# A rank search with its table laid out as 128 rows of 196 slots, where it was 112 rows of 224

## The chip, the core and the metric

The kernel runs on one core of a Trainium2 chip. Its metric is the device time of one execution in microseconds. The core has five engines that run their own instruction streams and meet at semaphores: TensorE (PE in the profile; PEld is its weight load), VectorE (DVE), ScalarE (ACT), GpSimd (POOL) and SyncE (SP, which here only issues DMAs).

## What is computed

The reference chains four graph layers over 50,000 nodes of 128 float32 features and 25,000 edges, whose arrays `src` and `dst` hold node numbers; `dst` is sorted. After each layer the input is added back and every row is normalised.

```
x = layernorm(x + sage_two_convolutions(x, edges))
x = layernorm(x + attention_over_three_relations(x, edges, edge_type))
x = layernorm(x + gcn(x, edges))                 # weights by degree
x = layernorm(x + gine_with_edge_features(x, edge_attr, edges))
```

Each layer gathers the rows of the nodes in `src`, sums them by `dst`, and multiplies by small weights. A node that is no edge's `dst` gets nothing from its neighbours, so for most nodes all layers are row-wise.

## The kernel before

The kernel is written engine by engine; phases follow one another with a full meeting of all engines between them: `prepare` (weights folded, index arrays loaded), `index_stage`, `first_pass`, `sage`, `gat_messages`, `attention`, `gat_combine` (its tiles are named `gb_...`), `gcn` and `last_layer`.

`first_pass` runs two streams side by side, 98 groups each. The "n" stream takes 512 nodes at a time through everything that a node without neighbours needs: load `X`, turn it (PE), two products with `wr1` and `wr2` (line 1057 and 1062), ReLUs on ACT (line 1113), `add_y` (DVE, line 1150), the product with `pair_mix` (PE, line 1045), and three normalisations, whose sums of squares are ACT's (lines 880, 883) and whose scalings are DVE's (lines 889, 1156, 1166, 1175, 1181, 1186). It stores four tables. The "e" stream takes 256 edges at a time: POOL gathers `XS` and `XD` by indirect DMA (line 966), PE turns and multiplies them, DVE sums by segment (line 1193) and joins (lines 1200, 1208), and SP keeps `XD` in `x_own` and stores `HR`.

The e stream also finds for each of 256 source nodes whether it is some edge's `dst`, and the place of its last edge in sorted order: the rank search. `prepare` lays `dst` out as a table of `NR` rows with `SLOTS` entries each and makes `rank_steps` (`NR` x `SLOTS`+1, the step of each slot from row to row) and `rank_from` (one threshold per row). `slot_f` holds the numbers of the slots, on all 128 partitions. For each group of 256 edges:

- `load_asked` (SP, line 1004) spreads 256 source numbers to the `NR` partitions of `ASK`, one copy for each;
- `step` (POOL, line 977) compares them with `rank_from` and writes `STEP`, zeros and ones;
- `rank` (PE, line 1099) multiplies two halves of `STEP` with `rank_steps` into one PSUM bank, `SLOTS`+1 columns for each half: what is left is, for each asked node, the row of the table in which it must lie;
- `match` (DVE, line 1217) compares these `SLOTS` values with the asked number, multiplies by `slot_f` and adds up along the row, twice for each group, and copies the counts of rows (line 1220).

The order of the work is written by hand, as a list of (stream, lag, stage) for each engine; each engine works through its list once for a step, in order. DVE's list is

```
run(dve, ("n", 3, scale_x1), ("n", 3, scale_y2), ("n", 2, add_y), ("e", 3, join), ("e", 1, total), ("n", 4, scale_x3), ("e", 2, match), ("n", 3, scale_x2), ("n", 3, add_y3),
    ("e", 1, add_bias))
```

POOL's list is the two gathers and `step`; PE has `rank` third, after two turns and before `mul_h1`; SP's has `load_asked` between the load of `X` and the five stores, and `keep` last. POOL's second gather waits until the `XD` of two groups before is stored (`kept`). PE's `rank` waits for `stepped`, and for `matched` of the group before. A step loop runs two groups for each turn.

Of the kernel before, what the change touches and what calls it, by code (L numbers as in the profile page):

```python
# [32 lines left out]
TINY = 1.0e-30  # L33
LN_EPS = 1e-5
BN_EPS = 1e-3
SLOTS = 224
TAIL_FIRST = 49 * 512


# [136 lines left out]
def rank_rows(raws, dst, E, rows):  # L176

    loads = []
    for p in range(rows):
        start, skip = (p - 1) * SLOTS, SLOTS if p == 0 else 0  # L180
        n = min(E - start, 2 * SLOTS + 1) - skip
        if 0 < p and n == 2 * SLOTS + 1:
            continue
        if n > 0:
            loads.append((raws[p:p + 1, skip:skip + n],
                          dst[start + skip:start + skip + n].rearrange("(a n) -> a n", a=1)))
    whole = (E - 1) // SLOTS - 1
    near = dst[0:whole * SLOTS].rearrange("(p n) -> p n", n=SLOTS)
    after = dst[SLOTS:(whole + 1) * SLOTS].rearrange("(p n) -> p n", n=SLOTS)
    loads += [(raws[1:whole + 1, 0:SLOTS], near), (raws[1:whole + 1, SLOTS:2 * SLOTS], after),  # L190
# [2245 lines left out]
```

## Time and profile before

| | us |
|---|---|
| median of 3 runs | 2627.25 (2625.13 to 2634.06) |
| the profiled execution, its time | 2630.13 |
| its span, first to last instruction | 2628.4 |
| mean granted TensorE clock | 0.936 |

The profile is of one execution. The span is what the trace covers; 1.7 us of that execution's time lie around it. Lines such as L1217 are lines of the kernel; tiles are named as in the program, without buffer numbers, so `dn_HIT` is both buffers of `HIT`.

### The profile page before, as it was taken

The numbers are of one execution on the slowest core, as the hardware profiler recorded it, in microseconds if no ns is written. First come the engines' busy times: TensorE is split into PE (matmuls) and PEld (weight loads), VectorE is DVE, ScalarE is ACT, GpSimd is POOL, SyncE is SP. The second block draws the span as 40 slices with busy tenths as digits, with TensorE's granted clock in tenths as the row PEclk, the third lists the DMA queues.
The fourth block names the chain that finished last, engine by engine and source line by source line (L and its number), as shares of the span: only waits on it lengthen the run. The fifth ranks groups of instructions, "written<-read, shape, count | busy, mean of one in ns | idle before, by whom it ended". The sixth has DMA issues, their size and how long they took to land. (4 is left out here: it accounts for less than half of the span.)

```text
span 2628.4 us, 61062 instructions
## 1 busy us (share of the span) xinstructions
PE 2102.5 (80%) x12354; PEld 1602.1 (61%) x12452; DVE 2022.4 (77%) x5260; ACT 1821.0 (69%) x6996; POOL 1638.9 (62%) x1705
## 2 busy tenths in 40 slices
PE   0589999999999688868999249979997888798872
PEld 0266666666666577755555148868886565566651
DVE  6779999999999577767999878859998343477762
ACT  0379999999999477765555016549897666677762
POOL 1076777776777577727777013358784777647786
PEclk9599999999999799988999659989999999989997
DMA  1068888888788688855555009977776888754441
GB/s 38 1 207 263 263 267 265 267 263 264 254 267 272 182 242 238 236 172 134 148 144 140 16 24 304 327 210 235 233 233 198 239 250 257 229 145 123 125 120 40
DMA packets 645099, 514.94 MB, mean 196 GB/s; under 512 B 88315, under 2 KB 529010, under 8 KB 644996
## 3 DMA queue, kind: packets, MB, share of 16 engines
q1 hardware_dynamic: 600658, 426.24, 52.5%
q0 software_dynamic: 43904, 87.26, 12.7%
q10 hardware_dynamic: 462, 0.60, 0.1%
q8 instruction: 28, 0.46, 0.1%
q14 instruction: 47, 0.39, 0.1%
HBM read 259.32 MB, written 256.90 MB: 196 GB/s over the span
## 5 line engine op out<-in xcount | busy, mean ns | idle before, releaser
L2188 POOL DMA_INDIRECT out<-gi_OUT,gi_now x196 | 233.8, 1193 | 93.8 <-issue 50.0
L966 POOL DMA_INDIRECT dn_XD<-x,dn_ends x196 | 194.4, 992 | 150.4 <-DMA x_own<-dn_XD 101.9
L966 POOL DMA_INDIRECT dn_XS<-x,dn_ends x196 | 203.0, 1036 | 97.8 <-DMA dn_ends<-ends_i 51.3
L841 POOL DMA_INDIRECT lg_XS<-tab,lg_src_now x196 | 195.2, 996 | 85.7 <-issue 55.2
L1045 PE MATMUL dn_bank<-pair_mix,dn_YT 128*128 128x256 f32 x784 | 195.3, 392 | 58.3 <-DVE dn_YT L1150 58.2
L880 ACT ACTIVATE dn_sp_square<-dn_Y 128x128 f32<-128x128 f32 x784 | 230.5, 303 | 2.0 <-DVE dn_Y L1181 2.0
L823 POOL DMA_INDIRECT gc_XS<-tab,gc_src_now x196 | 197.4, 1007 | 53.9 <-issue 46.0
L823 POOL DMA_INDIRECT ga_XS<-tab,ga_src_now x196 | 186.4, 951 | 65.9 <-issue 47.2
L823 POOL DMA_INDIRECT s_XS<-tab,s_src_now x196 | 187.8, 958 | 62.0 <-issue 43.4
L1045 PEld LDWEIGHTS dn_bank<-pair_mix,dn_YT 128*128 128x128 f32 x784 | 140.9, 189 | 96.3 <-DVE dn_YT L1150 80.9
L1702 PE MATMUL ga_bank<-w_cat,ga_DFT 128*128 128x396 f32 x392 | 156.6, 523 | 7.6 <-DVE ga_Z L1781 5.1
L880 ACT ACTIVATION_READ_ACCUMULATOR dn_sp_square<-dn_Y 128x1 f32 x784 | 152.8, 195 | 0.0
L2302 DVE TENSOR_TENSOR lg_EW<-lg_XS,lg_EW 128x512 f32<-128x512 f32 x49 | 34.0, 693 | 149.6 <-DMA lg_XS<-tab,lg_src_now 149.4
L1728 ACT ACTIVATE ga_part<-ga_bank,is_type 128x128 f32<-128x128 f32 x196 | 70.7, 365 | 110.4 <-PE ga_bank L1702 106.8
L1965 POOL TENSOR_TENSOR gb_OUTN<-gb_OUT,norm 128x512 f32<-128x512 f32 x49 | 51.0, 1042 | 128.9 <-DVE gb_OUT L2050 126.5
L167 ACT ACTIVATE s_OUT<-s_Y,s_ln_shift,s_ln_rstd 128x128 f32<-128x128 f32 x196 | 80.7, 482 | 63.7 <-DVE s_ln_shift L160 62.3
L977 POOL TENSOR_SCALAR dn_STEP<-dn_ASK,rank_from 112x256 f32<-112x256 int32 x98 | 120.5, 1230 | 3.8
L2256 PE MATMUL lg_bank<-wm,lgt_MA 128*128 128x128 f32 x392 | 79.3, 284 | 42.1 <-DVE lgt_Y L2327 40.6
L1166 DVE SCALAR_TENSOR_TENSOR dn_Y<-dn_bank,dn_sp_rstd,bbar_row 128x128 f32<-128x128 f32 x392 | 109.4, 341 | 0.0
L1321 PE MATMUL lg_bank<-wm,lgt_MA 128*128 128x128 f32 x392 | 80.0, 287 | 34.7 <-DVE lgt_Y L1354 19.5
L1057 PE MATMUL dn_bank<-dn_XT,wr 128*128 128x512 f32 x196 | 105.4, 619 | 0.7 <-ACT dn_XT L1113 0.7
L880 ACT ACTIVATE dn_sp_square<-dn_bank 128x128 f32<-128x128 f32 x392 | 102.4, 283 | 0.8 <-PE dn_bank L1045 0.8
(411 smaller groups left out, 7512.6 us busy)
## 6 DMA issues: line engine op xcount, KB each, us to landing
dn_X<-x SPq DMA_DIRECT2D x98, 256.0 KB
tab<-dn_X1R SPq DMA_DIRECT2D x98, 256.0 KB
tab<-dn_H1R SPq DMA_DIRECT2D x98, 256.0 KB
tab<-dn_X2R SPq DMA_DIRECT2D x98, 256.0 KB
tab<-dn_X3R SPq DMA_DIRECT2D x98, 256.0 KB
x_own<-dn_XD SPq DMA_DIRECT2D x98, 128.0 KB
tab<-dn_HR SPq DMA_DIRECT2D x98, 128.0 KB
s_XD<-tab SPq DMA_DIRECT2D x49, 256.0 KB
```

What stands on the lines that cost most here:

```text
L167: last = self.kit.nc.scalar.activation(out[:, j, :], x[:, j, :], ACT.Identity, bias=self.shift[b % 2][:, j:j + 1], scale=self.rstd[b % 2][ ...
L823: pool.indirect_dma_start(self.bufs[b][:, j * T:(j + 1) * T], None, self.table, bass.IndirectOffsetOnAxis(ap=self.now[b][:, j:j + 1], axis ...
L841: pool.indirect_dma_start(self.bufs[b][:, j * T:(j + 1) * T], None, self.table, bass.IndirectOffsetOnAxis(ap=self.now[b][:, j:j + 1], axis ...
L880: last = nc.scalar.activation(self.square[:, j * D:(j + 1) * D], tile(j), ACT.Square, accum_out=self.sums[b][:, j:j + 1])
L966: pool.indirect_dma_start(buf[b][:, j * T:(j + 1) * T], None, x, bass.IndirectOffsetOnAxis(ap=ends[b][:, j, which:which + 1], axis=0)).the ...
L977: nc.gpsimd.tensor_scalar(STEP[b][:, :], ASK[b][:, :], k.rank_from[:, 0:1], None, ALU.is_gt).then_inc(stepped, 1)
L1045: last = nc.tensor.matmul(B[2 + j // 2][:, (j % 2) * 2 * D:(j % 2 + 1) * 2 * D], YT[b][:, j * T:(j + 1) * T], k.pair_mix[:, :], start=True ...
L1057: nc.tensor.matmul(B[6][:, :], k.wr1[:, :], XT[b][:, :], start=True, stop=True).then_inc(h1_mul, 1)
L1166: last = v.scalar_tensor_tensor(Y2[b][:, j * D:(j + 1) * D], B[2 + j // 2][:, (j % 2) * 2 * D + D:(j % 2 + 1) * 2 * D], sp1.rstd[b][:, j:j ...
L1321: self.nc.tensor.matmul(self.o_bank[:, at], self.MA[b % 2][:, at], k.wm2[:, 0, :], start=False, stop=False)
L1702: nc.tensor.matmul(B[3 + j][:, 0:R * D + RH], DFT[b][:, j * T:(j + 1) * T], k.w_cat[:, :], start=True, stop=True).then_inc(z_mul, 1)
L2188: pool.indirect_dma_start(out, bass.IndirectOffsetOnAxis(ap=now[b][:, j:j + 1], axis=0), OUT[b][:, j * T:(j + 1) * T], None, bounds_check= ...
```

## The change

One constant. `SLOTS` goes from 224 to 196; all that follows from it is worked out by the program.

```
-SLOTS = 224
+SLOTS = 196
```

`k.NR = k.NT * T // SLOTS` with 196 tiles of 128 edges gives 128 rows where it gave 112. So `ASK` and `STEP` have 128 partitions, with 256 columns as before; `rank_steps` is 128 x 197 instead of 112 x 225; `slot_i`, `slot_f` and `HIT` have 196 columns instead of 224; and `prepare`'s four work tiles have 128 rows of 392 or 393 columns instead of 112 of 448 or 449. `rank_rows` still makes 6 loads: the rows one by one at the two ends and four loads of all that lie between, 126 rows instead of 110. No instruction is added or taken away. The table tiles `rank_steps`, `slot_i` and `slot_f` live through the whole kernel; tiles that are made after them start 320 bytes lower in each partition (these three are 112 bytes of a partition shorter, and the program rounds each up to 32 bytes: 928 + 896 + 896 before, 800 + 800 + 800 after).

## Rows read from the trace of the kernel before

**Rows 1.** The page: the span in 40 equal slices, busy tenths.

```profile
PE   0589999999999688868999249979997888798872
DVE  6779999999999577767999878859998343477762
ACT  0379999999999477765555016549897666677762
DMA  1068888888788688855555009977776888754441
```

**Rows 2.** Busy time in the first pass, and DMA share.

```profile
core 0: us, PE busy (x) PEld busy (x) DVE busy (x) ACT busy (x) POOL busy (x), PEclk, DMA share, GB/s
150.00:660.00 510.00, 467.37 (x2489) 352.93 (x2488) 488.19 (x1520) 490.27 (x2276) 362.89 (x346) 1.00 0.82 262
```

**Rows 3.** Waits from 150 to 860 us: total, times, longest.

```profile
POOL dn_XD L966 <- DMA x_own<-dn_XD: 101.9, 55, 3.6
PE dn_bank L1045 <- DVE dn_YT L1150: 56.1, 91, 0.9
...
DVE dn_sp_rstd L889 <- ACT dn_sp_std L883: 1.5, 4, 0.7
PE dn_bank L1099 <- POOL dn_STEP L977: 1.4, 3, 0.6
```

**Rows 4.** Timeline of DVE, from one `add_y` to the next.

```profile
453.35 0.68 DVE L1150 TENSOR_TENSOR dn_YT<-dn_H2T,dn_XT 128x512 f32<-128x512 f32 x1
...
455.92 0.44 DVE L1217 SCALAR_TENSOR_TENSOR dn_HIT<-dn_bank,src_f,slot_f 128x224 f32<-128x224 f32 x1
...
456.29 0.44 DVE L1217 SCALAR_TENSOR_TENSOR dn_HIT<-dn_bank,src_f,slot_f 128x224 f32<-128x224 f32 x1
...
456.66 0.15 DVE L1220 COPY before<-dn_bank 128x2 f32 x1
456.73 0.16 DVE L889 RECIPROCAL dn_sp_rstd<-dn_sp_std 128x4 f32<-128x4 f32 x1
...
459.65 1.12 DVE L1166 SCALAR_TENSOR_TENSOR dn_Y<-dn_bank,dn_sp_rstd,bbar_row 128x128 f32<-128x128 f32 x4
460.68 0.68 DVE L1150 TENSOR_TENSOR dn_YT<-dn_H2T,dn_XT 128x512 f32<-128x512 f32 x1
```

**Rows 5.** Timeline of ACT: ends of square sums and what follows them.

```profile
453.28 0.30 ACT L883 ACTIVATE dn_sp_std<-dn_sp_sums,eps 128x4 f32<-128x4 f32 x1
453.49 0.67 ACT L1113 ACTIVATE dn_H1T<-dn_bank,bl_col 128x512 f32<-128x512 f32 x1
...
456.14 0.30 ACT L883 ACTIVATE dn_sp_std<-dn_sp_sums,eps 128x4 f32<-128x4 f32 x1
456.40 0.38 ACT L1113 ACTIVATE dn_XDT<-dn_bank 128x256 f32<-128x256 f32 x1
...
463.34 0.30 ACT L883 ACTIVATE dn_sp_std<-dn_sp_sums,eps 128x4 f32<-128x4 f32 x1
463.72 0.38 ACT L1113 ACTIVATE dn_XDT<-dn_bank 128x256 f32<-128x256 f32 x1
```

**Rows 6.** Instructions by line and form, first pass: busy us, mean ns.

```profile
L1166 DVE SCALAR_TENSOR_TENSOR dn_Y<-dn_bank,dn_sp_rstd,bbar_row 128x128 f32<-128x128 f32 x392 | 109.4, 341 | 0.0
L1217 DVE SCALAR_TENSOR_TENSOR dn_HIT<-dn_bank,src_f,slot_f 128x224 f32<-128x224 f32 x196 | 79.9, 445 | 0.0
L1045 PE MATMUL dn_bank<-pair_mix,dn_YT 128*128 128x256 f32 x784 | 195.3, 392 | 58.3 <-DVE dn_YT L1150 58.2
L1099 PE MATMUL dn_bank<-rank_steps,dn_STEP 112*128 112x225 f32 x392 | 91.2, 355 | 1.4 <-POOL dn_STEP L977 1.4
L1071 PE MATMUL dn_bank<-wl,dn_AG 128*128 128x128 f32 x392 | 59.8, 275 | 0.0
L977 POOL TENSOR_SCALAR dn_STEP<-dn_ASK,rank_from 112x256 f32<-112x256 int32 x97 | 119.5, 1233 | 3.7
```

**Rows 7.** Timeline of POOL and PE around one `step`.

```profile
405.38 1.47 POOL L977 TENSOR_SCALAR dn_STEP<-dn_ASK,rank_from 112x256 f32<-112x256 int32 x1
...
407.26 0.93 PE L1099 MATMUL dn_bank<-rank_steps,dn_STEP 112*128 112x225 f32 x4
```

**Rows 8.** Timeline of POOL in `prepare`: partitions x columns.

```profile
0.82 0.47 POOL L278 MEMSET ranks_raw<- 112x449 int32 x1 [0.29 <-POOLq L2423]
...
1.48 0.83 POOL L281 MEMSET one_chunk_f<- 7x896 f32 x1
```

**Rows 9.** DMA of the first pass, 150 to 860 us.

```profile
DMA packets 158231, 186.11 MB, mean 262 GB/s; under 512 B 31799, under 2 KB 91079, under 8 KB 158220
...
q1 hardware_dynamic: 146060, 161.06, 67.9%
...
dn_ASK<-src SPq DMA_DIRECT2D x94, 112.0 KB
```

**Rows 10.** DMA queue 1 in `gat_combine`, 1655 to 1715 us: packets, MB, share.

```profile
q1 hardware_dynamic: 39517, 19.62, 112.5%
```

**Rows 11.** DMA queue 1 in `last_layer`, 2360 to 2560 us.

```profile
q1 hardware_dynamic: 40017, 17.59, 31.1%
```

**Rows 12.** Timeline of `prepare`: the table's work, and DVE's end.

```profile
26.86 0.62 DVE L391 TENSOR_TENSOR ranks_equal<-ranks_value 112x448 f32<-112x448 f32 x1
...
32.11 0.37 POOL L323 CAST slot_f<-slot_i 128x224 f32<-128x224 int32 x1
...
65.14 0.40 DVE L466 COPY bn_parts<-bn_parts 128x128 bf16<-128x128 bf16 x3
```

## The prediction

> **What bounds the kernel now.** The change touches `prepare` and the first pass and nothing behind them but where tiles lie, so I read the whole first, to place the pass, and then only the pass. In the slices of the page the first pass is the flat stretch of slices 3 to 12 (the first is 0), where PE, DVE and ACT all stand at 9 and the DMA engines at 7 or 8 [rows 1]. Its busy times are close together: in 510 us DVE works 488.2 us (95.7%) and ACT 490.3 us (96.1%), PE 467.4 us, POOL 362.9 us, and the DMA engines have a share of 0.82 [rows 2]. Busy shares do not decide between DVE and ACT. The waits do: PE waited 56.1 us for `dn_YT`, which DVE makes, in 91 of the groups, while DVE waited for ACT only 1.5 us in all, 4 times [rows 3]. So the others wait for DVE, and DVE for nobody.
>
> The timeline of DVE says the same more strictly. From one `add_y` to the next it takes 460.68 - 453.35 = 7.33 us, and inside, each instruction starts before its forerunner's listed end: the first HIT is listed from 455.92 to 456.36 and the second starts at 456.29 [rows 4]. 98 groups of 7.33 us are 718 us, which is the pass. In ACT the reader is to look at what follows a square root. After the one at 453.28 the next instruction starts 0.21 us later (453.49), so its chain can follow this tightly. After 456.14 it takes 0.26 us, after 463.34 0.38 us [rows 5]: 0.05 and 0.17 us in which ACT could have started and had not been given its input, in two groups. ACT thus has some 0.1 us to spare in a group by these two places alone. It is the second engine, and not far behind.
>
> **The change part by part.**
>
> *HIT on DVE, on the path.* The columns go from 224 to 196, twice in a group, 196 times in all. The trace has the same kind of instruction, from the same PSUM to the same SBUF, with 128 columns: 341 ns, against 445 ns for 224 [rows 6]. That is 104 / 96 = 1.08 ns for a column, and 28 columns fewer are 30.3 ns. By starts in the timeline it is much the same: HIT follows HIT after 0.37 us, and the four of line 1166 take 1.03 us to the next instruction, 0.26 us each [rows 4], so 0.11 / 96 = 1.15 ns for a column and 32 ns. I take 30.3 ns: 196 x 30.3 = 5.9 us. The bounds: if none of it scaled, nothing; if all 445 ns scaled with the columns, 445 x 28 / 224 = 55.6 ns, 10.9 us. The 128-column form lies on the same line as the first estimate, so I keep 5.9. The read of the sum and the copy of line 1220 have the same sizes as before: nothing.
>
> *`rank` on PE, off the path.* The columns go from 225 to 197, four matmul records in a group. From 128 columns (275 ns) to 256 (392 ns) a record grows 0.91 ns for a column [rows 6], so 28 fewer take up to 26 ns from each record, some 0.1 us a group. It buys nothing directly: PE already waits 56.1 us for DVE's `dn_YT` [rows 3], and would wait longer. The contraction over 128 rows instead of 112 I cost at nothing, because the 112-row record with 225 columns (355 ns) lies at or just under the line through the 128-row ones (275 + 97 x 0.91 = 364 ns) [rows 6]; if rows did count in full, 16 / 112 of 355 ns is 51 ns a record, 0.2 us a group, still under the 0.6 us of PE's wait in a group (56.1 / 91).
>
> *`step` on POOL, off the path.* 256 columns as before, 128 partitions for 112. Two clears of `prepare` show that POOL's time goes with columns and not with partitions: 112 x 449 took 0.47 us and 7 x 896 took 0.83 us [rows 8]. So nothing. If partitions did count in full, 1233 ns [rows 6] would become 1409 ns, 0.18 us more. Cover: in the group shown `step` ends at 405.38 + 1.47 = 406.85 us and `rank` starts at 407.26 [rows 7], 0.41 us later, because PE still had two turns ahead of it in its list. What would be late without that cover is `rank`, then `mul_h1` behind it in PE's queue, then ACT's `H1T`.
>
> *`load_asked` on SP's queue.* One DMA in a group as before, 128 KB for 112 [rows 9]. Queue 1 spent 0.679 x 16 x 710 = 7713 us of engine time on 161.06 MB, 47.9 us for a MB, so 16 KB more are 0.8 us of engine time, 0.05 us on each of 16 engines. The other stores of the group stand behind it in the same queue, and so does `keep`, for which POOL waits 101.9 us in all [rows 3]: POOL's `XD` gather, and behind it `step`, come up to 0.05 us later. The same 0.41 us of cover holds it. If it were all on the path it would be 98 x 0.05 = 4.9 us.
>
> *`prepare`.* DVE's compare of line 391 takes 0.62 us for 448 columns; 392 are 0.55 us or a little more, 0.07 us gained, since DVE works on until 65.14 us [rows 12]. POOL's table work is over at 32.5 us, long before that, so its savings are hidden behind DVE's list. The loads are still six.
>
> *The tiles that move by 320 bytes.* I cost them at nothing, and the trace lets this be weighed. In `gat_combine`, whose tiles start 224 bytes past a multiple of 256, a MB on queue 1 took 1.125 x 16 x 60 / 19.62 = 55.0 us of engine time [rows 10]; in `last_layer`, whose tiles start 96 bytes past one, 0.311 x 16 x 200 / 17.59 = 56.6 us [rows 11]. Both move rows of 512 bytes. [...]
>
> *Sum.* 2630.13 - 5.9 - 0.07 = 2624.1 us for the profiled execution. It lies 2.9 us above the median of the runs, so against the median: 2627.25 - 6.0 = 2621.2 us. What a measurement of this kernel can tell from no change is about 0.3%, 7.9 us, so this forecast is a gain too small to be told.
>
> **The rivals.**
>
> *ACT takes over.* ACT is as busy as DVE [rows 2] and has 0.05 + 0.17 us to spare in two groups [rows 5], 0.11 us in one, against the 0.06 us by which DVE's group gets shorter. For it: if that spare time is itself a delay that DVE does not cause, none of it can be used, and the gain is between 0 and half, 2624 to 2627 us. Against it: ACT waits there for PE, PE for DVE. I give it 0.14.
>
> *The instruction scales as a whole.* HIT's price per column is higher than that of line 1166, because it adds up along the row. Then the gain is 8 to 10.9 us, 2616 to 2619 us. For it: the estimate by starts is the higher one. Against: the 30.3 ns already come from whole durations. 0.17.
>
> *The rank chain becomes the bound, slower.* Place: from `load_asked` and `keep` on queue 1 over POOL's `XD` gather and `step` to `rank`. Price: 0.18 us if POOL's time goes with partitions and 0.05 us of DMA, 0.23 us a group. It decides from the point at which POOL's chain has less than 0.23 us to spare; the shown group has 0.41 us [rows 7], and `rank` waited for `step` only 3 times [rows 3]. Were nothing to spare, 98 x 0.23 = 22.5 us would be added and DVE's gain would go into waiting: 2650 us. 0.07.
>
> *The moved tiles change what a packet costs.* From the rows, the widest difference between stages with different starts is 56.6 to 55.0, 2.9%. It would be on the path only where the DMA engines are full, in `gat_combine`, some 155 us long (its two slices of 9 and part of the 7 behind them, 65.7 us each [rows 1]): 4.5 us either way, 2617 to 2626 us. [...] 0.07.
>
> **How the numbers follow.** The forecast, a gain of 4 to 7.9 us, has 0.55. Faster by more than 0.3%: 0.17 of the second rival, 0.02 of the last, and 0.04 of the forecast, whose gain lies only 1.9 us under the bound: 0.23. Slower: 0.07, the third. Within: 0.70. The time is the forecast's, 2621.2. The range leaves out the third rival and the tail of the second: from 2613, under the 2616 of a HIT that scales whole by the 3 us which runs differ from their median, to 2632, 5 us above the top of the ACT case for the same reason.
>
> **What would show it.** In the profile after, the HIT rows of 128x196 near 415 ns, DVE's distance from `add_y` to `add_y` near 7.27 us, `rank` near 330 ns a record, `step` still near 1.23 us, PE's wait for `dn_YT` longer than 56 us, queue 1 at the same engine time for a MB in `gat_combine`, and everything behind the first pass shifted by some 6 us and otherwise unchanged. The prediction is wrong if the distance of `add_y` stays at 7.33 us while HIT is shorter (then ACT or PE holds the pass), if `rank` begins to wait for `step`, or if stages behind the pass change length.

## The result: slower by 0.3%

The median of 12 runs is 2637.52 us (2627.24 to 2642.6), against 2626.52 us (2621.86 to 2634.74) of the kernel before, in 12 runs beside it. The ratio is 1.0031 with a 95% interval of 1.0017 to 1.0046: slower, by about as much as can be told at all. The forecast was 2621.2 us with a range up to 2632, so the time lies outside it, on the other side. The profiled execution took 2637.68 us, its span is 2636.0 us at a mean granted clock of 0.935, against 2630.13, 2628.4 and 0.936 before.

First the slices of the page, as in [rows 1]:

```profile
PE   0688989999989598886999438979999788888882
DVE  6779999999999577776988887859999334467672
ACT  0379999999999577775555214649898566667772
DMA  2068888788887688874555108987777788854441
```

The pass is still the flat stretch of slices 3 to 12, a little longer; PE has 8s in it where it had none, which says that something now holds PE up. The same 510 us as in [rows 2], in the same columns:

```profile
150.00:660.00 510.00, 459.92 (x2432) 340.14 (x2431) 476.83 (x1484) 478.81 (x2217) 366.83 (x338) 1.00 0.80 257
```

DVE, ACT and PE all did less in the same time, 1484 instructions of DVE for 1520, and POOL alone was busier. The DMA share fell from 0.82 to 0.80: the DMA engines are not fuller than before. The granted clock was 1.00, as in [rows 2]. The instructions themselves became what was forecast (first pass by line and form, as [rows 6]):

```profile
L1217 DVE SCALAR_TENSOR_TENSOR dn_HIT<-dn_bank,src_f,slot_f 128x196 f32<-128x196 f32 x192 | 72.7, 416 | 0.0
...
L977 POOL TENSOR_SCALAR dn_STEP<-dn_ASK,rank_from 128x256 f32<-128x256 int32 x98 | 113.6, 1160 | 3.7
...
L1099 PE MATMUL dn_bank<-rank_steps,dn_STEP 128*128 128x197 f32 x388 | 85.2, 342 | 21.6 <-POOL dn_STEP L977 21.5
```

HIT takes 416 ns for 445. `rank` takes 342 ns, but 21.6 us of idle time stand before it now, where [rows 6] have 1.4. The waits from 150 to 860 us, as [rows 3] (total, times, longest), show the rest:

```profile
POOL dn_XD L966 <- DMA x_own<-dn_XD: 107.4, 51, 3.3
...
PE dn_bank L1045 <- DVE dn_YT L1150: 37.8, 52, 1.0
...
PE dn_bank L1099 <- POOL dn_STEP L977: 21.0, 41, 1.3
ACT dn_H1T L1113 <- PE dn_bank L1057: 18.8, 43, 1.4
DVE dn_sp_rstd L889 <- ACT dn_sp_std L883: 16.3, 43, 0.6
```

Before, PE waited for DVE in 91 groups and for `step` in 3. Now it is 52 and 41: about every second group is no longer DVE's. DVE, which waited for ACT 4 times, does so 43 times. The timeline of PE, ACT and DVE, in the order of that chain, over one long group and one short:

```profile
505.50 0.93 PE L1099 MATMUL dn_bank<-rank_steps,dn_STEP 128*128 128x197 f32 x4 [0.50 <-POOL dn_STEP L977]
...
506.27 1.02 PE L1057 MATMUL dn_bank<-dn_XT,wr 128*128 128x512 f32 x2
...
506.70 0.68 DVE L1150 TENSOR_TENSOR dn_YT<-dn_H2T,dn_XT 128x512 f32<-128x512 f32 x1
...
507.48 0.69 ACT L1113 ACTIVATE dn_H1T<-dn_bank,bl_col 128x512 f32<-128x512 f32 x1 [0.41 <-PE dn_bank L1057]
...
510.47 0.18 DVE L889 RECIPROCAL dn_sp_rstd<-dn_sp_std 128x4 f32<-128x4 f32 x1 [0.37 <-ACT dn_sp_std L883]
...
514.52 0.68 DVE L1150 TENSOR_TENSOR dn_YT<-dn_H2T,dn_XT 128x512 f32<-128x512 f32 x1
```

`rank` waits 0.50 us for `step`; `mul_h1` (line 1057) stands behind it in PE's queue, so ACT's `H1T` is 0.41 us late, ACT's squares after it are late, and DVE waits 0.37 us for their root. That group of DVE takes 514.52 - 506.70 = 7.82 us, and the one before it (`add_y` at 499.43) 7.27 us, as forecast. The long and the short group alternate through most of the pass: from 150 to 840 us 41 of 91 groups are longer than 7.6 us, where 7 of 93 were before.

Why is `step` late? It stands on POOL behind the gathers of `XD`, and these wait for `keep`. POOL's timeline after, then before:

```profile
501.84 1.05 POOL L966 DMA_INDIRECT dn_XD<-x,dn_ends  x1 [2.30 <-DMA x_own<-dn_XD]
503.20 1.27 POOL L966 DMA_INDIRECT dn_XD<-x,dn_ends  x1 [0.30 <-issue]
504.50 0.94 POOL L977 TENSOR_SCALAR dn_STEP<-dn_ASK,rank_from 128x256 f32<-128x256 int32 x1
...
508.51 0.95 POOL L966 DMA_INDIRECT dn_XD<-x,dn_ends  x1 [0.31 <-issue]
...
516.77 1.23 POOL L966 DMA_INDIRECT dn_XD<-x,dn_ends  x1 [2.12 <-DMA x_own<-dn_XD]
```

```profile
447.35 0.95 POOL L966 DMA_INDIRECT dn_XD<-x,dn_ends  x1 [2.30 <-DMA x_own<-dn_XD]
448.60 0.96 POOL L966 DMA_INDIRECT dn_XD<-x,dn_ends  x1 [0.30 <-issue]
...
453.77 1.08 POOL L966 DMA_INDIRECT dn_XD<-x,dn_ends  x1 [0.31 <-issue]
...
461.90 0.94 POOL L966 DMA_INDIRECT dn_XD<-x,dn_ends  x1 [2.11 <-DMA x_own<-dn_XD]
```

`XD` has two buffers, so the gather of one group can start when the `keep` of two groups earlier has landed: a loop over two groups. From wait to wait it took 461.90 - 447.35 = 14.55 us in this turn before, and two groups of DVE of 7.33 us are 14.66. The two groups of DVE beside this turn took 460.68 - 445.94 = 14.74, as L1181 took 0.78 us in the first, for 0.69, beside the `step` of 449.60:

```profile
445.94 0.68 DVE L1150 TENSOR_TENSOR dn_YT<-dn_H2T,dn_XT 128x512 f32<-128x512 f32 x1
...
450.31 0.78 DVE L1181 TENSOR_TENSOR dn_Y<-dn_X2R,b_row 128x512 f32<-128x512 f32 x1
```

One turn does not tell which is ahead. From 150 to 845 us, 37 turns of two groups start and end with this wait; their median is 14.76 us, and that of two groups of DVE 14.75. The two are coupled and keep in step, so what is shown is that the loop was within some 0.1 us of DVE's own work. After, this turn takes 516.77 - 501.84 = 14.93 us (the median of 38 such turns is 15.08) and two groups of DVE would be 2 x 7.27 = 14.54. SP's queue divides the loop, after and then before:

```profile
507.30 0.50 SPq L999 DMA_DIRECT2D dn_ends<-ends_i  x1
...
512.94 0.44 SPq L1009 DMA_DIRECT2D x_own<-dn_XD  x1
```

```profile
452.50 0.50 SPq L999 DMA_DIRECT2D dn_ends<-ends_i  x1
...
458.10 0.50 SPq L1009 DMA_DIRECT2D x_own<-dn_XD  x1
```

| us | gather of `XD` to `feed_ends` | to `keep`'s issue | to the next gather |
|---|---|---|---|
| before | 452.50 - 447.35 = 5.15 | 5.60 | 3.80 |
| after | 507.30 - 501.84 = 5.46 | 5.64 | 3.83 |

Of the 0.38 us by which this turn is longer, 0.31 lie in the first part, and in it the pair of gathers takes 2.63 us (501.84 to 504.47) instead of 2.21. Its second gather, 1.27 us for 0.96, runs beside two DVE instructions with both inputs in SBUF, L1175 and L1181:

```profile
502.95 0.69 DVE L1175 TENSOR_TENSOR dn_X2R<-dn_Y,dn_sp_rstd 128x512 f32<-128x512 f32 x1
503.75 0.69 DVE L1181 TENSOR_TENSOR dn_Y<-dn_X2R,b_row 128x512 f32<-128x512 f32 x1
```

The other turns say the same. As means over the 37 turns before and the 38 after, the first part takes 5.33 and 5.63 us, and in it the pair of gathers 2.26 and 2.67 us; the pair is longer than 2.4 us in 3 turns before and in 35 after. The part in which SP's queue holds the larger broadcast takes 5.43 and 5.38 us: it does not become longer.

Behind the pass, time came back. The first gather of `sage` starts at 893.9 us for 876.4, 17.5 us late, and the whole is 7.6 us longer: the later stages took 2636.0 - 893.9 = 1742.1 us, for 1752.0 before. So these two profiles show two effects, of opposite sign.

### The profile page after: what moved, and what is told of

Read it like the earlier page. It is cut to its first block and busy times, and to the rows that moved or that the text cites. A ratio compares the mean times of both kernels' runs of the same rounds, so it can differ in the third digit from the quotient of the medians.

```text
span 2636.0 us, 61160 instructions
## 1 busy us (share of the span) xinstructions
PE 2126.1 (81%) x12452; PEld 1596.3 (61%) x12452; DVE 2023.3 (77%) x5260; ACT 1819.6 (69%) x6996; POOL 1642.7 (62%) x1705
## 5 line engine op out<-in xcount | busy, mean ns | idle before, releaser
L966 POOL DMA_INDIRECT dn_XD<-x,dn_ends x196 | 208.1, 1062 | 156.0 <-DMA x_own<-dn_XD 109.9
L2188 POOL DMA_INDIRECT out<-gi_OUT,gi_now x196 | 228.4, 1165 | 92.7 <-issue 51.5
L823 POOL DMA_INDIRECT gc_XS<-tab,gc_src_now x196 | 202.2, 1032 | 53.9 <-issue 46.0
L1702 PE MATMUL ga_bank<-w_cat,ga_DFT 128*128 128x396 f32 x392 | 156.9, 524 | 7.6 <-DVE ga_Z L1781 5.2
L977 POOL TENSOR_SCALAR dn_STEP<-dn_ASK,rank_from 128x256 f32<-128x256 int32 x98 | 113.6, 1160 | 3.7
L2256 PE MATMUL lg_bank<-wm,lgt_MA 128*128 128x128 f32 x392 | 80.3, 287 | 35.3 <-DVE lgt_Y L2327 33.9
L1099 PE MATMUL dn_bank<-rank_steps,dn_STEP 128*128 128x197 f32 x392 | 86.0, 342 | 21.6 <-POOL dn_STEP L977 21.5
```

The costliest lines, as they stand in the source:

```text
L823: pool.indirect_dma_start(self.bufs[b][:, j * T:(j + 1) * T], None, self.table, bass.IndirectOffsetOnAxis(ap=self.now[b][:, j:j + 1], axis ...
L966: pool.indirect_dma_start(buf[b][:, j * T:(j + 1) * T], None, x, bass.IndirectOffsetOnAxis(ap=ends[b][:, j, which:which + 1], axis=0)).the ...
L977: nc.gpsimd.tensor_scalar(STEP[b][:, :], ASK[b][:, :], k.rank_from[:, 0:1], None, ALU.is_gt).then_inc(stepped, 1)
L1099: last = nc.tensor.matmul(B[0][:, j * (SLOTS + 1):(j + 1) * (SLOTS + 1)], STEP[b][:, j * T:(j + 1) * T], k.rank_steps[:, :], start=True, s ...
L1702: nc.tensor.matmul(B[3 + j][:, 0:R * D + RH], DFT[b][:, j * T:(j + 1) * T], k.w_cat[:, :], start=True, stop=True).then_inc(z_mul, 1)
L2188: pool.indirect_dma_start(out, bass.IndirectOffsetOnAxis(ap=now[b][:, j:j + 1], axis=0), OUT[b][:, j * T:(j + 1) * T], None, bounds_check= ...
```

## The experiments

Each was timed beside the kernel before on the same chip, four experiments to a set (e1 to e4, e5 to e8, and so on); experiments of different sets are compared through this ratio. `before` and `after` in the edits say which kernel they start from. The third column is the start of the first gather of `sage` in the profile, the end of the pass (876.4 before, 893.9 after); the fourth, from 150 to 840 us, how often `rank` waited for `step` (3 and 40). A profile is one execution, which can lie some us from the median.

| run | ratio (95%) | pass ends, us | waits for `step` |
|---|---|---|---|
| e1, HIT alone | 1.0008 (0.9997 to 1.0018) | 874.3 | 4 |
| e2, broadcast alone | 1.0048 (1.0030 to 1.0067) | 893.3 | 30 |
| e3, after at the old starts | 1.0036 (1.0023 to 1.0049) | 883.2 | 11 |
| e4, the same, HIT of 224 | 1.0046 (1.0033 to 1.0059) | 885.2 | 8 |
| e5, after, 112 rows filled | 0.9983 (0.9967 to 0.9999) | 880.6 | 20 |
| e6, after, `load_asked` last | 0.9989 (0.9976 to 1.0003) | 877.6 | 4 |
| e7, after, `keep` early | 0.9925 (0.9912 to 0.9937) | 866.2 | 0 |
| e8, before, `keep` early | 0.9968 (0.9953 to 0.9983) | 873.3 | 0 |
| e9, before, tiles 192 bytes higher | 0.9966 (0.9955 to 0.9976) | 877.5 | 5 |
| e10, HIT of 160 | 0.9989 (0.9976 to 1.0002) | 871.6 | 2 |
| e11, e8 with broadcast | 0.9986 (0.9974 to 0.9998) | 874.1 | 0 |
| e12, e7 at the old starts | 0.9959 (0.9945 to 0.9974) | 866.1 | 0 |
| e13, HIT of 160, broadcast | 1.0041 (1.0026 to 1.0057) | 882.6 | 20 |
| e14, HIT of 160, 64 rows | 0.9954 (0.9937 to 0.9971) | 866.4 | 1 |
| e15, before, 32 bytes higher | 1.0004 (0.9990 to 1.0018) | 877.7 | 4 |
| e16, before, 224 bytes higher | 0.9970 (0.9957 to 0.9983) | 875.2 | 0 |

### Which part of the change costs: e1 to e4

Three theories: A, DVE's shorter group alone throws the streams out of step; B, the larger broadcast into `ASK`; C, the moved tiles.

**e1** (before): only HIT shortened.

```
-HIT[j][:, :], B[0][:, j * (SLOTS + 1):j * (SLOTS + 1) + SLOTS], k.src_f[:, tile], k.slot_f[:, :],
+HIT[j][:, 0:196], B[0][:, j * (SLOTS + 1):j * (SLOTS + 1) + 196], k.src_f[:, tile], k.slot_f[:, 0:196],
```

> The table stays 112 rows of 224 and the DMAs, POOL's and PE's work and all addresses stay as before; only DVE's HIT reads the first 196 of 224 slots (the last 28 slots of each row are left out of the search). Theory A, DVE's shorter group alone: DVE does 7.28 us where it did 7.33, the loop of two groups over POOL's XD gather, SP's keep and the landing of x_own becomes the bound at some 15.1 us, every second group of DVE takes 7.8 us, and rank waits for step some 40 times; slower than before, ratio 1.003 to 1.007. Theory B, the larger ASK broadcast (128 rows instead of 112) lengthens that loop: here it is not there, so DVE's gain shows, ratio 0.997 to 0.999, rank waits for step 3 times. Theory C, the tiles moved by 320 bytes: also 0.997 to 0.999.

**e2** (before): only the broadcast enlarged; `step` reads 112 rows as before.

```
-pair("ASK", (k.NR, E2), I32)  ...  to_broadcast([k.NR, n])  ...  tensor_scalar(STEP[b][:, :], ASK[b][:, :],
+pair("ASK", (T, E2), I32)     ...  to_broadcast([T, n])     ...  tensor_scalar(STEP[b][:, :], ASK[b][0:k.NR, :],
```

> Before, with ASK loaded into 128 partitions instead of 112 (16 rows more that nobody reads); DVE unchanged. Theory A (DVE's shorter group): same as before, ratio 0.999 to 1.001, DVE's distance 7.33 and 7.42 us. Theory B (the larger broadcast): slower, 1.003 to 1.007, every second group late and rank waiting for step some 40 times. Theory C (addresses): same.

**e3** (after): unused tiles of 320 bytes behind `slot_f` and 192 behind HIT put every tile where it was before.

```
+sb("lower", [T, 80])
+kit.sb("dn_lower", [T, 48], F32, ctx)
```

> The changed kernel with unused tiles put in so that every tile behind the table and HIT has the address that it had before. Theory A: the first pass as long as in the changed kernel (STEP's last start some 19 us later than before), ratio 1.003 to 1.007. Theory B: the same. Theory C (addresses): the pass is back at the length of before or 6 us shorter, ratio 0.997 to 1.000. If the addresses helped the stages behind the pass, which were 10 us shorter in the changed kernel's profile, the ratio is above the 1.0031 of the changed kernel by up to 0.004.

**e4** (after): as e3, and HIT works on 224 columns of the bank.

```
-HIT[j][:, :], B[0][:, j * (SLOTS + 1):j * (SLOTS + 1) + SLOTS],
+HIT[j][:, :], B[0][:, 170 * j:170 * j + 224],
```

> The kernel of the run before this one (128 rows of 196, addresses as before) with DVE's HIT put back to 224 columns: it reads 28 columns of the other half too, so the search gives other numbers; all else equal. Theory A: DVE's group is 7.33 us again and nothing is late, ratio 0.999 to 1.001 against before. Theory B (128 rows in ASK): still slower, 1.003 to 1.007. Theory C: between, no statement but equal to the run before this one.

A fell: e1 is neither slower nor faster, and e4, whose HIT is as long as before, is as slow as e3. C, as the cause of the loss, fell: with the old starts the loss is there (e3), though the pass grows less in e3's profile than in that of the change (883.2 us to 893.9). B stands: the broadcast alone makes 0.48%, and brings most of the waits of the changed kernel with it (waits of e2):

```profile
POOL dn_XD L966 <- DMA x_own<-dn_XD: 109.5, 65, 3.0
...
PE dn_bank L1099 <- POOL dn_STEP L977: 15.5, 30, 0.8
```

It brings the long gathers too: the pair is over 2.4 us in 24 of the 27 turns of two groups in e2, and in 5 of 35 in e1.

e1 says something else too: 5.9 us by price, and nothing of it in the ratio; in its profile the pass ends 2.1 us earlier. Its POOL still waits for `keep`:

```profile
POOL dn_XD L966 <- DMA x_own<-dn_XD: 102.1, 58, 2.6
```

### How 16 rows can cost that much: e5 to e8

Three theories: D, they lengthen the loop from the gather of `XD` over SP's queue and `keep` back to the gather; E, they only shift the phase of the streams; F, the broadcast slows all transfers.

**e5** (after): 112 of 128 rows filled from DRAM, the other 16 cleared once.

```
-sp.dma_start(ASK[b][:, 0:n], ... to_broadcast([k.NR, n]))
+sp.dma_start(ASK[b][0:112, 0:n], ... to_broadcast([112, n]))
```

> The changed kernel (128 rows of 196, DVE's shorter HIT, moved tiles), but load_asked fills 112 rows of ASK as before; the other 16 rows stay zero, so the last 16 rows of the table are left out of the search. Theory D, the 16 rows more in the broadcast lengthen the loop over POOL's XD gather, SP's keep and x_own, which was as long as two groups of DVE: the pass is back at its length before, ratio 0.997 to 1.001, rank waits for step under 10 times. Theory E, the loop was only tipped over by a changed phase of POOL's and DVE's instructions, by whatever change: still 1.002 to 1.006.

**e6** (after): `load_asked` behind `keep` in SP's list.

```
-("n", 0, load), ("e", 0, load_asked), ("n", 3, store(...)) ... ("e", 5, store_h), ("e", 1, keep))
+("n", 0, load), ("n", 3, store(...)) ... ("e", 5, store_h), ("e", 1, keep), ("e", 0, load_asked))
```

> The changed kernel with load_asked moved in SP's list from the second place of a group to the last, behind keep, so that its 128 KB stand behind x_own's store in the queue and not ahead of it. Theory D (the broadcast delays x_own by standing ahead of it): POOL's wait for x_own ends earlier, ratio 0.995 to 0.999. Theory F, the broadcast slows all transfers wherever it stands: still 1.002 to 1.005. Theory E (phase): anything, most likely 1.000 to 1.005.

**e7** (after) and **e8** (before): `keep` second in SP's list, ahead of the load and the stores.

```
-("e", -1, feed_ends), ("n", 0, load), ... ("e", 5, store_h), ("e", 1, keep))
+("e", -1, feed_ends), ("e", 1, keep), ("n", 0, load), ... ("e", 5, store_h))
```

> The changed kernel with keep moved in SP's list from the last place of a group to directly behind feed_ends, ahead of some 1.4 MB of loads and stores. The loop over XD, keep and x_own becomes some 4 to 5 us shorter, so DVE bounds every group. Theory D: DVE's distance is 7.28 and 7.37 us throughout, rank hardly waits for step, ratio 0.995 to 0.998. Theory F (the broadcast slows all transfers): gathers land later still, 1.000 to 1.004. Theory E (phase): POOL's instructions still collide with DVE's, but nothing waits for them: 0.995 to 0.999.

> The kernel before with the same move of keep. Theory D: the few long groups vanish and DVE bounds all of them at 7.33 and 7.42 us, ratio 0.998 to 1.000, and the run before this one is 5 to 7 us faster than this one, which is the gain that the prediction had for DVE. Theory F: 0.998 to 1.000 too, and the run before this one slower than this one.

D stands as to the place: the loss goes when the 16 rows are not moved (e5), and as much when they are moved but don't lie ahead of `keep` (e6), with the same bytes in all; F would have kept it there. Not all of it goes in e5's profile, whose pass ends at 880.6 us and whose `rank` waits 20 times, where under 10 were expected; and both ratios hold what the moved starts give (e9 below). E, as an effect of any change whatever, fell with e5; that the 16 rows act by shifting the phase is not excluded. With `keep` early the changed kernel gains 0.75% and beats both; at the old starts it is 0.41% (e12 below). Its waits from 150 to 840 us:

```profile
POOL dn_XS L966 <- PE dn_bank L1066: 92.3, 86, 1.2
...
PE dn_bank L1045 <- DVE dn_YT L1150: 53.0, 93, 0.9
...
DVE dn_sp_rstd L889 <- ACT dn_sp_std L883: 1.0, 2, 0.6
```

No wait for `x_own` and none for `step` is left; POOL's idle time has moved to PE's turns. PE waits for DVE in nearly every group again: this is the pass that the prediction described, bound by DVE alone. SP's queue of e7, to be read against that of after:

```profile
502.66 0.52 SPq L999 DMA_DIRECT2D dn_ends<-ends_i  x1
503.48 0.40 SPq L1009 DMA_DIRECT2D x_own<-dn_XD  x1
504.07 0.36 SPq L986 DMA_DIRECT2D dn_X<-x  x1
```

`keep` is issued 0.82 us after `feed_ends`, not 5.64. And here HIT pays in the pass: that of e7 ends 7.1 us before that of e8 (866.2 to 873.3), where the prediction had 5.9, and DVE's median distance is 7.27 us to 7.33. In the timed runs less of it can be told: at the starts of e8 the changed kernel has 0.9959 (e12) to 0.9968, from different sets, with intervals that overlap.

### Was the kernel before at that bound already: e10, e11, e13, e14

**e10** (before): HIT over 160 of the 224 slots, which by DVE alone is a gain.

```
-HIT[j][:, :], ... + SLOTS], k.src_f[:, tile], k.slot_f[:, :],
+HIT[j][:, 0:160], ... + 160], k.src_f[:, tile], k.slot_f[:, 0:160],
```

> The kernel before with HIT over 160 of the 224 slots (64 slots of each row are left out of the search): DVE's own work is 0.14 us shorter in a group, more than twice the saving of the change. Theory D, the loop over XD, keep and x_own was as long as DVE's work already: two groups stay at 14.6 to 14.7 us, ratio 0.999 to 1.001, the same as with 196 columns. If DVE were the bound: 13.6 us saved, ratio 0.995.

**e11** (before): the edits of e8 and e2 together.

> The kernel before with keep moved ahead and ASK loaded into 128 partitions (16 rows that nobody reads). Theory D: with the loop out of the way the larger broadcast costs nothing: groups of 7.33 us throughout, the same ratio as with 112 rows and keep moved, 0.996 to 0.998. Theory F (the broadcast slows all transfers): 0.003 to 0.005 more than that.

**e13** and **e14** (before): e10 with the broadcast of e2, and e10 with 64 rows filled and the rest cleared.

> HIT over 160 of 224 slots, so that the loop over XD, keep and x_own and not DVE sets the pass, and ASK filled to 128 partitions; to be read beside the run with 112 (two groups in 14.7 us) and the next with 64. Theory D1, the broadcast costs the loop its bandwidth alone: 16 KB are 0.05 us, 0.05 to 0.1 us for two groups, 14.8 us, ratio 0.999 to 1.001. Theory D2, it costs the loop more than its bytes (as 15.1 us for two groups in the run with ASK at 128 suggests): 14.9 to 15.2 us, ratio 1.002 to 1.006.

> The same with 64 rows filled (48 rows of the table are left out of the search as well). Theory D1: 48 KB less are 0.15 us a group, two groups 14.4 to 14.6 us, and DVE's 7.19 us becomes visible in part, ratio 0.995 to 0.999. Theory D2 with a price in proportion to rows (0.35 us for 16): the loop falls below 14.38 us, DVE sets the pass, ratio 0.994 to 0.996. If only the step from 112 to 128 counts: as with 112, 0.999.

e10 moved 0.11%, with an interval that reaches past 1, for an instruction that became 67 ns shorter (378 for 445) twice in each of 98 groups, 13.1 us or 0.50% by price. Its waits:

```profile
POOL dn_XD L966 <- DMA x_own<-dn_XD: 107.5, 81, 3.2
...
PE dn_bank L1045 <- DVE dn_YT L1150: 54.3, 94, 1.9
```

POOL waits for `keep` in 81 groups, not 55, and `rank` waits for `step` only twice: POOL meets the loop nearly each time. DVE still waits for almost nothing (for ACT 3.3 us in all); its instructions became longer instead. L1181 before, in e10 and in e8:

```profile
L1181 DVE TENSOR_TENSOR dn_Y<-dn_X2R,b_row 128x512 f32<-128x512 f32 x96 | 69.3, 722 | 9.8
L1181 DVE TENSOR_TENSOR dn_Y<-dn_X2R,b_row 128x512 f32<-128x512 f32 x97 | 74.5, 768 | 9.9
L1181 DVE TENSOR_TENSOR dn_Y<-dn_X2R,b_row 128x512 f32<-128x512 f32 x97 | 67.1, 692 | 9.9
```

It takes over 0.74 us only where a `step` ran beside it: in 32 groups before, 80 in e10 and none in e8, from 150 to 840 us. 46 ns more in 97 groups are 4.5 of the 13.1 us that e10 should have gained; and the 30 ns of before over e8 are 2.9 us, nearly the whole 3.1 us by which e8's pass ends earlier. So the kernel before stood at both bounds, and a faster DVE alone could gain next to nothing. That the loop holds DVE through these meetings with `step`, and not through a wait, is argued; no run separates the two. e14 shortens the broadcast by 48 rows and gets the gain (0.9954), e13 lengthens it by 16 and loses 0.41%. e11 is the counter-test: with `keep` out of the loop, the broadcast costs the pass nothing that can be seen (874.1 us to the 873.3 of e8). Its ratio is 0.0018 above that of e8, from another set of runs, with intervals that overlap; whether some of the cost is left there is open.

With HIT at 160, the pass ends at 866.4 with 64 rows, 871.6 with 112 and 882.6 with 128: 48 rows are worth 5 us, the next 16 are worth 11. This does not tell how the cost goes with rows, since DVE's own work gives e14 a floor: e8's 873.3 less 13.1 us is 860, an estimate, so the 48 rows could not give more than some 11 us. The bytes of 16 rows are 0.05 us a group by the prediction's price, 4.9 us in all, less than 11. What the profiles show beside them are the gathers that meet L1175 and L1181, 1.27 us for 0.95, in a pattern of two groups that repeats itself: the pair of gathers is over 2.4 us in 16 of 20 turns in e13, and in 4 of 12 in e10. So the pattern comes with the 16 rows, here as in e2. Why they shift the gathers onto these instructions, no run shows.

### The time that came back: e9, e12, e15, e16

Theory G: where tiles start matters for the later stages. **e9**, **e15** and **e16** are the kernel before with one unused tile behind `slot_f`, of 192, 32 and 224 bytes. e9 gives all later tiles the same distance from a multiple of 256 as the change does. **e12** is e7 with the two tiles of e3.

```
+sb("lower", [T, 48])      # e9; 8 in e15, 56 in e16
```

> The kernel before with one unused tile of 192 bytes behind slot_f, so that all later tiles start at the same place modulo 256 bytes as in the changed kernel; nothing else differs. Theory G, the stages behind the first pass gain from where their tiles start: they are together 8 to 12 us shorter (1742 us from the first gather of sage to the end, against 1752), ratio 0.995 to 0.998, if the pass itself stays. If the moved tiles make the pass longer as well (by 5 to 10 us), the ratio is 0.999 to 1.001. No effect of addresses, as the prediction had it: 1.000, and 1752 us.

> 128 rows of 196, keep moved ahead, and unused tiles put in so that every later tile has its address of before. Theory D: groups of 7.27 us; 6 us faster than the kernel with keep moved and 112 rows of 224, ratio 0.994 to 0.996. Theory G (addresses help the later stages): the stages behind the pass take 1752 us, some 9 us more than with the moved tiles, so it is slower than the kernel with the moved tiles (0.9925) by 0.003 to 0.004. No effect of addresses: 0.992 to 0.993.

> The kernel before with one unused tile of 32 bytes behind slot_f: gat_combine's tiles start at a multiple of 256 (before 224 past one), last_layer's scatter at 128 past (before 96), the first pass at 64 (before 32). [...]

> The kernel before with one unused tile of 224 bytes behind slot_f: the first pass, gcn's and last_layer's gathers start at a multiple of 256 (before 32 past one), gat_combine at 192 (before 224), last_layer's scatter at 64 (before 96). [...]

The starts alone are worth 0.34% (e9) and 0.30% (e16), or nothing (e15, 1.0004). What was expected of e15 and e16 was the author's estimate, and no row of a trace had shown it. e12 against e7 gives the same size in the other direction: 0.9959 to 0.9925, with passes of equal length. In the profiles, the stages behind the pass take 1735.8 to 1743.2 us in the four kernels with the starts of the change (after, e5, e6, e7), and 1747.2 to 1758.3 us in the eleven with those of before. But e9's own profile shows no gain there (2628.5 - 877.5 = 1751.0 us; that execution took 2630.21 us, 7 us more than e9's median), so which stage has it in e9 isn't shown. Nor do the parts simply add: by e2 and e9 the change would come to 1.0048 - 0.0034 = 1.0014, and it has 1.0031; by e3 the old starts cost only 0.05%. In the profiles the changed kernel lost more in the pass than e3 did (893.9 to 883.2) and gained more behind it.

In `gat_combine`, by the turns of its values on PE (first and last start), of after and of e15:

```profile
L760 PE MATMUL gb_bank<-ident,gb_V x196: 272/273/422, 1592.8 to 1743.1; 128*128 128x128 f32 x196
```

```profile
L760 PE MATMUL gb_bank<-ident,gb_V x196: 272/273/476, 1574.8 to 1733.6; 128*128 128x128 f32 x196
```

150.3 us after and 158.8 in e15, whose tiles of this stage start at a multiple of 256 bytes; before it was 153.3 (1574.0 to 1727.3). The kernel whose tiles are aligned to 256 bytes has the longest of the three. Kernels with the same starts differ by up to 4 us (149.8 in e5 and 154.0 in e7; 152.9 in e1 and 156.9 in e12), so only this is shown: the aligned one is not shorter.

## Why the prediction was wrong, step by step

**"So the others wait for DVE, and DVE for nobody"** is the step that failed. It was true of that trace and didn't mean that DVE alone set the pace, nor that what one of its instructions saves stays saved. The longest wait of [rows 3] stood above the one that was used: POOL for `x_own`, 101.9 us, 55 times. It was read as the price of a rival, and the length of the loop behind it was never taken. The distance of 7.33 us was that of one group; the group before it took 7.41, and the mean from 150 to 840 us is 7.39, already more than the 7.33 of e8. After the change the mean is 7.55, where 7.27 was forecast. From wait to wait it is 14.55 us in the turn shown, within some 0.1 us of two groups of DVE. e10 and e1 show that a shorter HIT gained next to nothing there (0.9989 and 1.0008), the profiles of e7 and e8 that the pass gains the whole price once the loop is out of the way. The prediction named two signs of being wrong that came: `rank` began to wait for `step`, and stages behind the pass changed length.

**HIT** was sized right (415 forecast, 416 measured; from 224 to 160 columns, 445 to 378 ns in e10, it is 1.05 ns a column, so the rival by which it scales as a whole fell), its effect wasn't: of 5.9 us "on the path" e1 shows none (1.0008, from 0.9997).

**`load_asked`** was put at 0.05 us a group, hidden by 0.41 us of cover, and at 4.9 us if nothing hid it. Alone it cost 0.48%, 12.6 us of 2631.91 (e2), 0.13 us a group: more than the upper bound. The queue behind the broadcast did not become longer (5.38 us for 5.43). The cover was read from one group; the pair of gathers, 0.42 us longer in the turn shown, is as long as all of it: `step` ends at 505.44 and `rank` starts at 505.50.

**The third rival**, the rank chain, had the place and the order right (`keep` on queue 1, the gather, `step`, `rank`, `mul_h1`, `H1T`), with a chance of 0.07 and a price of 22.5 us before the loss of DVE's gain. The price was built on POOL's time going with partitions, and that part is not what happened: `step` of 128 rows has a mean of 1160 ns for 1233. The pass itself ended 17.5 us later in the profile. It was given so little since `rank` had waited for `step` only 3 times; but a count of waits tells where the bound is, not how far the next one is behind.

**`rank`** at 330 ns a record: 342 as a mean over the pass, 330 as a median in e7. **`prepare`**: line 391 takes 0.57 us for 0.62, as forecast within 0.02 us.

**The moved tiles** were put at nothing, and 4.5 us either way as a rival. They are worth up to 0.34%, 9 us (e9), and nothing in another place (e15); the changed kernel against e3 shows 0.05%. What the prediction weighed, 55.0 and 56.6 us of engine time for a MB in two stages with different starts, left nothing proved about other ways in which a start can matter. In `gat_combine` a start at a multiple of 256 bytes did not stand out either: queue 1 spent 1.071 x 16 x 60 / 18.85 = 54.5 us on a MB in e15, which has it, and 1.135 x 16 x 60 / 20.22 = 53.9 after, which does not, against 55.0 before [rows 10]. The rows of e15 and of after, from 1655 to 1715 us as there:

```profile
q1 hardware_dynamic: 37964, 18.85, 107.1%
```

```profile
q1 hardware_dynamic: 40714, 20.22, 113.5%
```

**Open** stay three things: why 16 rows shift the gathers onto DVE's instructions, how the cost goes with rows, and which tile's start the later stages feel.

## What to carry to other kernels

Where a buffer is handed round between engines and queues, measure its loop (the distance from one wait for it to the next wait for the same buffer) and set it beside the groups of the engine that seems to bound the work; here a bound within 1% swallowed a gain and turned 16 KB into a loss. An engine that waits for nobody can still lose time: see whether its instructions have become longer (L1181 here, 768 ns in e10 for 692 in e8). A store on which a buffer depends belongs ahead of the loads and stores that nobody is waiting for: that one move gave 0.32% by itself (e8), and with the change 0.75%, of which the moved starts hold 0.34% (e12). And a change that shifts tiles should be timed against itself at the old starts before a third of a per cent is believed in either direction.

## What the runs showed of the hardware

- An indirect gather on POOL had no fixed price. In the first pass before it takes 0.94 to 1.04 us where less than 0.2 us of a DVE instruction with two inputs from SBUF (L1150, L1175, L1181, L1186) runs beside it, and 1.23 to 1.32 us where 1 us or more does; between these both lengths occur (0.94 to 1.49 us). `step` goes the same way before, 0.93 to 0.95 us with less than 0.2 us and 1.17 to 1.50 us with 1 us or more; after, it takes 0.94 us at 504.50 and 1.42 at 510.75, and L1181, where `step` met it, took 0.78 us for 0.69:

```profile
510.75 1.42 POOL L977 TENSOR_SCALAR dn_STEP<-dn_ASK,rank_from 128x256 f32<-128x256 int32 x1
...
511.48 0.78 DVE L1181 TENSOR_TENSOR dn_Y<-dn_X2R,b_row 128x512 f32<-128x512 f32 x1
```

  So the two were slower beside each other; by what means, these rows do not show.
- The start of tiles changed the whole by 0.3% at a shift of 192 or 224 bytes (0.9966 in e9, 0.9970 in e16), and not at one of 32 (1.0004 in e15).
- The time of POOL's compare did not go with partitions: 0.93 us at the least for 112 rows and for 128.
